# Graph network: edge coefficients computed in layer 0's pass, spread fills, edge scores finished in layer 1's first pass

## The edit

- The coefficients of an edge's relation (one-hot of the type, product with the table, sum) are computed in l0 instead of l2 and stored into four columns of the edge's source record; l2 reads them with the record. The table is laid out basis-major once.
- The padding fills of the row table are spaced, each waiting for two more rounds of the first scatter.
- In l1a the destination's score is fetched too, as a bf16 product with the score split into three bf16 pieces. VectorE adds the pieces and the source score, takes the leaky ReLU and writes the edge score into the gathered rows, which are stored after that.
- In l1b only the maximum is fetched, in the same way; ScalarE casts the one-hot to bf16 for it, the order of the stages changes, and the records are staged one group earlier.
- GpSimd zeroes a part of l2's sums after l1a's gathers.

```diff
-        coefs = sb("coefs", [P, RING, GROUP, BASES])
+        coefs = sb("coefs", [P, 2, GROUP, BASES])
...
+        FILL_PACE = NAT_GROUPS // RING * 4 // 5 // ROW_FILLS
...
+        plain16 = sq.rearrange("p q u n -> p (q u n)").bitcast(BF16)[:, 0:2 * GROUP * P].rearrange(
+            "p (q u n) -> p q u n", q=2, u=GROUP)
...
+        cast16 = wide.rearrange("p q u n -> p (q u n)").bitcast(BF16)[:, 0:2 * GROUP * P].rearrange(
+            "p (q u n) -> p q u n", q=2, u=GROUP)
...
+                if c0:
+
+                    act.wait_ge(s_nscat[0], 64 * (c0 // FILL_CHUNKS * FILL_PACE))
                 act.dma_start(rows_dram[0:P * CHUNKS, :].rearrange("(p c) k -> p (c k)", p=P)[:, c0 * XROW:c1 * XROW],
...
-                pipeline(sp, [(stage, 0)] + ([(also, 0)] if also is not None else []))
+                pipeline(sp, [(stage, 1), (also, 0)] if also is not None else [(stage, 0)])
...
+            for h in range(2):
+                sp.wait_ge(s_cstored[h], 16 * (GROUPS // 2) + 16)
...
+            pool.memset(rel_ahead, 0.0).then_inc(s_relz, 1)
...
-            def copy_hotT(ps, scale=1.0, bias=0.0):
-                def f(i, q):
-
-                    act.wait_ge(ps.turned, when(i, q, 1 if ps is p1b else 5))
-
-                    if ps is p1a:
-                        act.wait_ge(p1a.weighted, 8 * i + (2 * q + 2))
-                    elif ps is p1b:
-                        act.wait_ge(ps.spread, when(i, q, 1))
-                    else:
-                        act.wait_ge(ps.summed, when(i, q, 3))
-                    act.activation(hotT[:, q % 2].rearrange("p u n -> p (u n)"),
-                                   turned16[q % 2] if ps is p1a else banks[4 + q % 2], ACT.Copy,
-                                   scale=scale, bias=bias).then_inc(ps.hotT, 1)
-                return f
+            def plain_hotT(i, q):
+
+                act.wait_ge(p1a.turned, when(i, q, 5))
+                act.wait_ge(s_score, when(i, q, 1))
+                act.activation(plain16[:, q % 2].rearrange("p u n -> p (u n)"), turned16[q % 2], ACT.Copy
+                               ).then_inc(s_plain, 1)
+
+            def absent_hotT(i, q):
+
+                act.wait_ge(p1a.weighted, 8 * i + (2 * q + 2))
+                act.activation(hotT[:, q % 2].rearrange("p u n -> p (u n)"), turned16[q % 2], ACT.Copy,
+                               scale=ABSENT, bias=-ABSENT).then_inc(p1a.hotT, 1)
+
+            def cast_hot(i, q):
+                act.wait_ge(p1b.hot, when(i, q, 1))
+                act.wait_ge(p1b.turned, when(i, q, 1))
+                act.activation(cast16[:, q % 2], hot[:, q], ACT.Copy).then_inc(s_cast, 1)
+
+            def copy_hotT(i, q):
+                act.wait_ge(p1b.turned, when(i, q, 3))
+                act.wait_ge(p1b.spread, when(i, q, 1))
+                act.activation(plain16[:, q % 2].rearrange("p u n -> p (u n)"), turned16[q % 2], ACT.Copy
+                               ).then_inc(p1b.hotT, 1)
...
+            def store_coefs(i, q):
+                act.wait_ge(s_coef, 12 * i + (3 * q + 3))
+                act.dma_start(recS_dram.rearrange("(p c) k -> p c k", p=P)[:, ds(16 * i + 4 * q, 4), SREC - BASES:SREC],
+                              coefs[:, q % 2]).then_inc(s_cstored[q % 2], 16)
+            pipeline(act, [(turn_back, 1), (take_rows, 0), (store_coefs, 0)])
...
-                act.wait_ge(s_gathered[q], p1a.gathered(i))
+                act.wait_ge(s_edge, 12 * i + (3 * q + 3))
                 act.dma_start(xp_edges[:, ds(16 * i + 4 * q, 4), :], G[:, q]).then_inc(s_rows_stored[q], 16)
-            pipeline(act, [(store_rows, 1), (copy_hotT(p1a, ABSENT, -ABSENT), 2)])
+            pipeline(act, [(plain_hotT, 2), (absent_hotT, 2), (store_rows, 0)])
...
-            pipeline(act, [(copy_hotT(p1b), 3), (exponentials, 2)])
+            pipeline(act, [(exponentials, 2), (cast_hot, 4), (copy_hotT, 3)])
...
-                act.wait_ge(s_coef, 12 * i + (3 * q + 3))
                 for u in range(GROUP):
                     act.wait_ge(p2.used, 16 * i + (4 * q + u + 5))
                     for b in range(BASES - 1):
                         ins = act.activation(wide[:, u, b, :], hot[:, q, u, :], ACT.Copy,
-                                             scale=coefs[:, q, u, b:b + 1])
+                                             scale=stS[:, q, u, 4 + b:5 + b])
...
-                    pe.wait_ge(ps.hot, when(i, q, 1))
+                    pe.wait_ge(ps.hot if ps is p1a else s_cast, when(i, q, 1))
                     pe.wait_ge(ps.hotT, when(i, q, 1))
                     for u in range(GROUP):
-                        if ps is p1a:
-                            ins = pe.transpose(turned16[q % 2][:, u * P:(u + 1) * P], hot16[:, q, u, :], ident16)
-                        else:
-                            ins = pe.transpose(banks[4 + q % 2][:, u * P:(u + 1) * P], hot[:, q, u, :], ident)
+                        ins = pe.transpose(turned16[q % 2][:, u * P:(u + 1) * P],
+                                           hot16[:, q, u, :] if ps is p1a else cast16[:, q % 2, u, :], ident16)
                     ins.then_inc(ps.turned, 1)
                 return f
+
+            tiles_ahead = {}
+
+            def pick_pieces(i, q, side, done, ahead):
+
+                if q % ahead == 0:
+                    _, tiles_ahead[done] = nc.values_load_multi_w_load_instructions(
+                        mapD[0:1, ds(8 * i + 2 * q, PAIRS_OF_GROUP * ahead)], engines=[mybir.EngineType.PE], min_val=0,
+                        max_val=BUCKETS - 1, skip_runtime_bounds_check_because="the maps hold tiles")
+                tiles = tiles_ahead[done][q % ahead * PAIRS_OF_GROUP:]
+                for u in range(GROUP):
+                    ins = pe.matmul(banks[6 + q % 2][:, PIECES * u:PIECES * (u + 1)], plain16[:, q % 2, u, :],
+                                    att3[:, ds(tiles[u // PAIR], 1), side].rearrange("p t k h -> p (t k h)"),
+                                    start=True, stop=True)
+                ins.then_inc(done, 1)
...
-            pipeline(pe, [(turn_hot(p1a), 2), (spread_scores, 0)])
+            def score_dst(i, q):
+                pe.wait_ge(s_plain, when(i, q, 3))
+                if not (isinstance(i, int) and i == 0 and q < 2):
+                    pe.wait_ge(s_edge, 12 * i + (3 * q - 5))
+                pick_pieces(i, q, 0, s_score, RING)
+            pipeline(pe, [(turn_hot(p1a), 2), (score_dst, 0), (spread_scores, 0)])
...
-                tiles = load_tiles(mapD, i, q)
-                for u in range(GROUP):
-                    ins = pe.matmul(banks[6 + q % 2][:, 2 * HEADS * u:2 * HEADS * (u + 1)], hotT[:, q % 2, u, :],
-                                    att[:, ds(tiles[u // PAIR], 1), 0:2 * HEADS], start=True, stop=True)
-                ins.then_inc(p1b.spread, 1)
+                pick_pieces(i, q, 1, p1b.spread, 2)
...
             def edge_coefs(i, q):
+                dve.wait_ge(s_staged[q], p0.staged(i))
                 dve.tensor_tensor(kind_hot, iota[:, 0:RELS].unsqueeze(1).to_broadcast([P, GROUP, RELS]),
                                   stS[:, q, :, KIND:KIND + 1].to_broadcast([P, GROUP, RELS]), ALU.is_equal
                                   ).then_inc(s_coef, 1)
                 shape = [P, GROUP, BASES, RELS]
                 dve.wait_ge(s_coef, 12 * i + (3 * q + 1))
                 dve.tensor_tensor(kind_coef, kind_hot.unsqueeze(2).to_broadcast(shape),
-                                  comps.rearrange("p r b -> p b r").unsqueeze(1).to_broadcast(shape), ALU.mult
+                                  comps_t.unsqueeze(1).to_broadcast(shape), ALU.mult
                                   ).then_inc(s_coef, 1)
                 dve.wait_ge(s_coef, 12 * i + (3 * q + 2))
-                dve.tensor_reduce(coefs[:, q], kind_coef, AX_X, ALU.add).then_inc(s_coef, 1)
+                dve.wait_ge(s_cstored[q % 2], 32 * i + (16 * (q // 2) + 16))
+                dve.tensor_reduce(coefs[:, q % 2], kind_coef, AX_X, ALU.add).then_inc(s_coef, 1)
...
-            pipeline(dve, [(hot_of(p0, stS, free_when_turned(p0)), 2), (copy_payload, 1),
+            pipeline(dve, [(hot_of(p0, stS, free_when_turned(p0)), 2), (edge_coefs, 1), (copy_payload, 1),
...
+            def split_scores(side, part):
+                rest = part
+                for k in range(SPLIT):
+                    piece = att3[:, :, side, k, :]
+                    then(dve.tensor_copy(piece, rest))
+                    if k < SPLIT - 1:
+                        then(dve.tensor_tensor(selfw2, rest, piece, ALU.subtract))
+                        rest = selfw2
+            split_scores(0, att[:, :, 0:HEADS])
+
+            def sum_pieces(q):
+                return banks[6 + q % 2][:, 0:GROUP * PIECES].rearrange("p (u k h) -> p u h k", u=GROUP, k=SPLIT)
+
+            def edge_scores(i, q):
+                dve.wait_ge(s_score, when(i, q, 3))
```

(62 more changed lines are left out.)

## The computation

```python
# layer 1: attention with a maximum per destination node, 4 heads of 32
xp = (feats @ W_src.T).reshape(n, H, C)
a_src = jnp.sum(xp * att_src, axis=-1)
a_dst = jnp.sum(xp * att_dst, axis=-1)
e = jax.nn.leaky_relu(a_src[src] + a_dst[dst], NEG_SLOPE)
m = jax.ops.segment_max(e, dst, num_segments=n)
ex = jnp.exp(e - m[dst])
s = jax.ops.segment_sum(ex, dst, num_segments=n)
msg = (ex / (s[dst] + 1e-16))[:, :, None] * xp[src]
out = jax.ops.segment_sum(msg, dst, num_segments=n)

# layer 2: relations, 4 bases
c_e = comps[edge_type]
hj_b = c_e[:, :, None] * h_j[:, None, :]
msg = jnp.einsum('ebd,bdf->ef', hj_b, bases)
msg = msg * alpha[edge_type] * norm[:, None]
out = jax.ops.segment_sum(msg, row, num_segments=n)
```

## The kernel as it stood

| | before |
|---|---|
| time, median of 3 | 15015.61 us (15011.18 to 15020.14) |
| profiled execution | 14974.65 us, span 14972.9 us |
| TensorE matmul busy | 9329.5 us, 62% |
| VectorE busy | 8766.1 us, 59% |
| ScalarE busy | 3417.1 us, 23% |
| GpSimd busy | 8502.9 us, 57% |
| mean granted TensorE clock | 0.824 of full speed |

### One profiled run, no edit

How to read it: one execution, slowest core, us unless ns; L and a number is a source line. 1 busy time by engine, 2 the same in 40 slices (tenths; PEclk the granted TensorE clock), 3 DMA queues, 4 the chain that set the end, 5 groups by cost and what they waited for, 6 DMA issues and landing times. The chain is left out here.

```text
span 14972.9 us, 239987 instructions
## 1 busy us (share of the span) xinstructions
PE 9329.5 (62%) x54568; PEld 7106.7 (47%) x54569; DVE 8766.1 (59%) x22591; ACT 3417.1 (23%) x9097; POOL 8502.9 (57%) x8473
## 2 busy tenths in 40 slices
PE   4660003555556768888878875777777677777665
PEld 2330002444445557777767763444444444444454
DVE  7771002333336767777767768999999422222598
ACT  2000001222220021111112223666666322222000
POOL 2777777777771047777710004777777477777200
PEclk7665555555559989999999997999998999999997
DMA  8000001111116634444454431111123233333553
GB/s 331 19 7 16 7 7 40 56 56 56 56 56 154 160 71 108 108 108 108 108 82 90 91 73 38 49 49 49 49 49 46 64 106 105 105 105 105 120 148 95
DMA packets 1531990, 1216.28 MB, mean 81 GB/s; under 512 B 840374, under 2 KB 1223724, under 8 KB 1527340
## 3 DMA queue, kind: packets, MB, share of 16 engines
q0 software_dynamic: 270720, 462.07, 13.4%
q1 hardware_dynamic: 1131836, 407.74, 12.3%
q10 hardware_dynamic: 129392, 345.99, 6.1%
HBM read 723.23 MB, written 484.31 MB: 81 GB/s over the span
## 5 line engine op out<-in xcount | busy, mean ns | idle before, releaser
L636 POOL DMA_INDIRECT gathered<-y_table,staged_src x1712 | 1929.3, 1127 | 2069.1 <-DMA staged_src<-rec_by_src 1546.0
L636 POOL DMA_INDIRECT gathered<-xp_table,staged_dst x1712 | 1643.9, 960 | 1405.5 <-issue 1284.0
L655 POOL DMA_INDIRECT gathered<-q_table,staged_rounds x1712 | 1679.6, 981 | 715.9 <-issue 601.2
L607 POOL DMA_INDIRECT rec_by_src<-staged_nat x1612 | 1589.9, 986 | 757.5 <-issue 472.0
L1231 DVE TENSOR_TENSOR hot<-iota,staged_src 128x512 bf16<-128x512 f32 (+1 forms) x856 | 589.6, 689 | 2401.6 <-DMA staged_src<-rec_by_src 2401.6
L617 POOL DMA_INDIRECT rows_by_dst<-gathered,staged_src x1712 | 1652.2, 965 | 532.8 <-issue 473.6
L988 PE MATMUL bank<-wide,gathered 128*128 128x384 f32 x3424 | 1470.5, 557 | 737.8 <-DVE sq L1487 611.1
L953 PE MATMUL bank<-ident,gathered 128*128 128x128 f32 x13696 | 1654.9, 280 | 427.0 <-DMA gathered<-xp_table,staged_dst 417.2
L953 PEld LDWEIGHTS bank<-ident,gathered 128*128 128x128 f32 x13696 | 1576.3, 192 | 496.0 <-issue 435.8
L787 ACT ACTIVATE wide<-hot,coefs 128x128 f32<-128x128 f32 x5136 | 1548.6, 387 | 958.3 <-DVE coefs L1271 898.3
L1374 DVE CUSTOM_DVE_ANT_0 wide<-bank,hotT 128x256 f32<-128x256 f32 x3424 | 1248.1, 421 | 588.5 <-PE bank L953 348.9
(11 more groups left out here) (270 smaller groups left out, 17060.1 us busy)
## 6 DMA issues: line engine op xcount, KB each, us to landing
xp_edges<-gathered ACTq DMA_DIRECT2D x428, 264.0 KB
gathered<-xp_edges SPq DMA_DIRECT2D x428, 264.0 KB, 2.8
region<-rows_by_dst SPq DMA_DIRECT2D x428, 262.0 KB, 3.1
rows_by_dst<-region ACTq DMA_DIRECT2D x28, 3930.0 KB, 97.0
hidden<-wide ACTq DMA_DIRECT2D x428, 256.0 KB, 2.1
wide<-hidden SPq DMA_DIRECT2D x216, 256.0 KB, 2.8
gathered<-hidden SPq DMA_DIRECT2D x212, 256.0 KB, 3.1
rows_by_dst<-gathered,staged_src POOLq DMA_INDIRECT x1712, 2.3
```

The source lines that it names most:

```text
L607: pool.indirect_dma_start(out=recS_dram, out_offset=offset(stN[:, q, u, SREC:NREC].bitcast(I32)), in_=stN[:, q, u, 0:SREC], in_offset=None ...
L636: pool.indirect_dma_start(out=G[:, q, u, 0:width], out_offset=None, in_=table, in_offset=offset(st[:, q, u, 0:1].bitcast(I32))).then_inc(s ...
L655: pool.indirect_dma_start(out=G[:, q, u, 0:FEAT], out_offset=None, in_=q_table, in_offset=offset(stM[:, h, q, u, 0:1].bitcast(I32))).then_ ...
```

## On the chip

The edit cost 13.7% of the run time.

| | before | after |
|---|---|---|
| time, median of 4 | 15013.4 us | 17076.3 us (17053.53 to 17086.69) |
| ratio | | 1.1371, 95% interval 1.1357 to 1.1385: slower |
| TensorE matmul busy | 9329.5 us | 9923.0 us |
| VectorE busy | 8766.1 us | 8594.4 us |
| GpSimd busy | 8502.9 us | 8439.5 us |

The account below looks back on a forecast made before the run. Each pass has its own limit: GpSimd's transfers in l0 and l1a, VectorE in l2, a VectorE chain in l1b. Terms -220 + 140 - 200 + 50 - 80 - 10 = -320 us give 14,700 us, range 14,480 to 14,930.

Parts of the forecast that it names:

- the term of +50 us for that pass: Layer 1's first pass: a bf16 product, three small VectorE operations and a later store, mostly within its slack, cost +50 us.
- The second pass, -200 forecast: Layer 1's second pass: new order hides VectorE's 224 us wait for exponentials, one operation goes, fp32 becomes bf16; -200 us.
- Layer 0, +140 forecast: Layer 0's pass: VectorE rises from 1.8 to 4.8 us a group, GpSimd somewhat slowed; 5.4 us a group, +140 us.
- counter-case: Layer 0: coefficients and small stores slow GpSimd, +350 us; l1a waits on VectorE and TensorE, +250; about 15,090; slower 0.07.
- forecast -220: Layer 2's pass: without the coefficient work GpSimd's pace limits it, 5.2 us a group; -220 us.
- 80 forecast: First scatter: fills spread one at a time beside a ring of four scattered groups hide about 80 us.
- The 10 us forecast for zeroing part of the sums ahead: Before layer 2: zeroing part of its sums ahead gives 10 us.

## Afterwards

### Why the prediction was wrong

The forecast was 14,700 us, a gain of 320; the kernel took 17,076, a loss of 2,063.

**Main cause: the store in layer 1's first pass moved behind VectorE's work and closed a ring of waits.** A group's records may be loaded only when the gathered rows of the group four before it have been stored. Before, that store waited for the gather alone. Now it waits for the edge scores that VectorE writes, and VectorE wants those very records at the start of its next step, because its one-hot runs four groups ahead with four buffers. So 4.2 us of VectorE work and 4.4 us of waiting for store and load follow one another, with short gaps between: 8.8 us a group instead of 5.1, 1,563 us of the 2,106 by which the profiled span grew. With nothing changed but that the record load waits for the gather and no longer for the store, the pass fell to 2210 us, where it had been 2201 before the change, and the kernel to 15,516 us. With the added work taken out and the store left behind VectorE it stayed at 3619 us, against 3702 us with that work on the same chip.

**The step that failed** was the term of +50 us for that pass: "a bf16 product, three small VectorE operations and a later store, mostly within its slack". The operations were within the slack (with the wait moved, all of them stay and the pass costs 9 us more than before). The later store was counted as a delay of one transfer, not as an edge between engines. The pass before had 27% of VectorE and 20% of TensorE idle, but slack in busy time says nothing of a new edge that returns to the engine it came from, with as many groups in it as there are buffers.

**The second pass, -200 forecast, +466 measured.** The forecast counted the wait that the new order removes, VectorE's for the exponentials, and no wait that it makes. The first did go: none is left. But with the arguments put first, TensorE's bf16 product, VectorE's arguments, one-hot and weighting, and TensorE's sums stand in a row: VectorE waits 1.8 us a group for the product (220.1 us in 122 groups) and TensorE 1.4 us for the weighted rows (175.0 us). The old order, with all else as in the change, took off 200 us (1562 us). A further 262 us over the kernel before remain, and their cause stays open; with the old order TensorE stood 1.1 us a group before the product, in the kernel before 0.6. With the old order TensorE's granted clock was 0.66 in the pass instead of 1.00; in the change itself it was 0.50, where a matmul of the sums took 443 ns, against 278 ns before. The Trainium skill, "TensorE: Matmul & The Clock Gate", section "What's actually happening", calls the lower clock the default, which activity releases. By that rule a loop that leaves TensorE idle may also run it at the lower clock; the trace agrees in that the clock fell where TensorE's busy share fell from 81% to 65%, although its instructions had become slower. Which came first was not separated.

**Layer 0, +140 forecast, +392 measured.** VectorE's coefficients cost less than I took, since the product fell to 0.99 us, and do not set the pace: with them but without their stores the pass took 2218 us, 5.18 us a group (5.09 before the change, 5.4 forecast), on a chip where it took 2376 to 2388 us with the stores. So the stores, which the forecast of this pass left out and its counter-case had as a side matter, cost about 165 us there. In the profile of the change the pass took 190 us longer than on that chip, and why is open. The stores are 428 transfers in pieces of 16 bytes, and the queue that carries them has 355,376 packets after and 129,392 before, for 3.5 MB more. The Trainium skill, "DMA: Bandwidth & Descriptors", section "Specifications", puts the least transfer for line rate at 512 bytes, with a read-modify-write below it. The trace agrees that they run far below it: in 1000 us of the pass these stores took 4.3% of the DMA engines' time for 1.37 MB, the scatters 13.4% for 44.31 MB. It does not show the read-modify-write. Beside these stores a scatter took 1031 ns, without them 985 ns, on the same chip.

**What held.** Layer 2 fell from 2459 to 2261 us (forecast -220, measured -198), on its way from VectorE's pace to nearly GpSimd's: 5.28 us a group where 5.2 was taken. The spread fills gave 91 us (80 forecast): 39 scatters instead of 20 in the same 50 us. The 10 us forecast for zeroing part of the sums ahead do not show: from the last weighted rows of the second pass to layer 2's first gather it took 195 us before and 196 us after.

The strongest counter-case, 15,090 us (its own terms add up to about 15,105), named VectorE and TensorE as the limits of the first pass. It too summed busy times and left the ring out, so the range missed by 2,146 us.

### What to carry to other kernels

When a change moves a store or a semaphore behind another engine's work, follow what waits for that store round to the engine again, and count steps: a ring over as many groups as there are buffers, whose return falls into the next step, adds its transfer latencies (here 4.4 us) to every group, however idle the engines are. A buffer should be released by its last reader, not by a later event that happens to imply it. Changing a lead can close another ring: with the one-hot three groups ahead VectorE's wait for records went, and the pass became slower still, 4362 us against 3702 us on the same chip.

### What the runs showed of the hardware

- The product of 128x800 fp32 elements on VectorE took 1619 ns in l2 with the table read with a stride of four elements, and 993 ns in l0 with it read in order; the layout and the place changed together.
- Stores of 16-byte pieces, 3.5 MB in all, cost GpSimd's scatters 46 ns each (1031 against 985 ns) and made them wait for their rows (26.1 us against 0.9 in 500 us). The same code of l0 took about 2380 us on one chip and 2553 to 2570 us on another.
- Loading four tile numbers at once into TensorE's registers goes with a stand of about 2.3 us before the product at every second group (153.1 us in 68 times); with two numbers a group, in the kernel before, it was 0.6 us at every group (96.0 us in 165 times).
